# Windowed attention on one Trainium2 core: turned P·V product, vector-engine masks, a four-place ring for keys and values, and tiles written out

**Profile.** The page is one execution under the profiler, slowest core; times in us unless marked ns, Lnnn a source line. Parts: engine busy times, 40 slices in busy tenths (PEclk is TensorE's granted clock), DMA queues, the critical chain, the costliest instruction groups (busy, mean ns, idle before and its releaser), DMA issues.

```text
span 6176.1 us, 216239 instructions
## 1 busy us (share of the span) xinstructions
PE 5245.8 (85%) x94075; PEld 3810.3 (62%) x94075; DVE 3873.2 (63%) x6314; ACT 3212.9 (52%) x9540; POOL 1801.5 (29%) x1025
## 2 busy tenths in 40 slices
PE   6999987768888888888888887888888888888886
PEld 5777774446666566665666665666656666566664
DVE  3444446567676577775777756777657676576775
ACT  3444433345555455554655545555555555455552
POOL 0000000033333333332333323333233333333332
PEclk9999998989999999999999999999999999999998
DMA  1000000010000000000000001000000001000001
GB/s 44 0 0 0 0 14 0 0 32 27 27 27 27 29 27 27 27 27 26 27 27 27 26 26 30 27 27 27 30 23 27 27 27 37 16 27 27 27 27 45
DMA packets 69375, 144.78 MB, mean 23 GB/s; under 512 B 16604, under 2 KB 40864, under 8 KB 67360
## 3 DMA queue, kind: packets, MB, share of 16 engines
q1 hardware_dynamic: 68512, 131.95, 7.3%
HBM read 27.06 MB, written 4.19 MB: 5 GB/s over the span
## 4 chain that ended last, share of the span: by engine, by line
DVE 32%; PE 24%; issue 14%; ACT 13%; POOL 0%; ACTq 0%; DVEq 0%; DMA 0%; POOLq 0%; SPq 0%
ACT arena L1128 9%; PE ps L936 8%; DVE arena L1218 7%; DVE arena L1213 7%; DVE arena L1211 4%; DVE arena L1212 4%; PE ps L951 3%; ACT arena L1106 3%; PE ps L977 3%; DVE arena L1241 3%; DVE arena L1248 2%; PE ps L1088 2%; PE ps L1073 2%; PE ps L1074 2%; ACT arena L1118 1%
## 5 line engine op out<-in xcount | busy, mean ns | idle before, releaser
L1128 ACT ACTIVATE arena<-ps,arena 128x64 f32<-128x64 f32 x3072 | 1202.6, 433 | 264.1 <-DVE arena L1252 264.1
L929 PE MATMUL ps<-Wqkv,XS 128*128 128x512 f32 x2304 | 1207.5, 635 | 25.3 <-DVEq L136 22.5
L936 PE MATMUL ps<-ident,arena 128*128 128x128 f32 x3072 | 576.0, 357 | 509.3 <-DVE arena L1241 504.7
L969 PEld LDWEIGHTS ps<-arena 32*32 32x32 f32 x49152 | 766.1, 105 | 349.6 <-issue 347.5
L969 PE MATMUL ps<-arena 32*32 32x64 f32 x49152 | 860.0, 217 | 69.7 <-DVE arena L1258 34.9
L1248 DVE TENSOR_REDUCE arena<-ps 128x8 f32<-128x512 f32 x384 | 265.6, 692 | 977.8 <-PE ps L951 977.8
L936 PEld LDWEIGHTS ps<-ident,arena 128*128 128x128 f32 x3072 | 484.8, 185 | 570.7 <-DVE arena L1241 539.5
L865 POOL COPY X<-arena 128x128 f32<-128x128 f32 x192 | 55.6, 290 | 2537.8 <-DVE arena L1278 2537.8
L1128 ACT ACTIVATION_READ_ACCUMULATOR arena<-ps,arena 128x1 f32 x3072 | 716.7, 233 | 0.0
L1116 ACT COPY arena<-ps 128x1024 f32<-128x1024 f32 x192 | 194.6, 1013 | 976.4 <-PE ps L936 976.4
L855 POOL TENSOR_TENSOR arena<-arena,half 128x16 f32<-128x16 f32 x192 | 556.8, 2900 | 157.8 <-DVE arena L1222 157.8
(11 more groups left out here) (184 smaller groups left out, 8096.6 us busy)
## 6 DMA issues: line engine op xcount, KB each, us to landing
arena<-arena SPq DMA_DIRECT2D x192, 384.0 KB, 3.5
arena<-arena SPq DMA_DIRECT2D x192, 128.0 KB, 3.4
Wqkv<-in_L_ffn_Wqkv SPq DMA_DIRECT2D x7, 1536.0 KB, 6.5
Wo<-in_L_ffn_Wo SPq DMA_DIRECT2D x7, 512.0 KB, 6.9
X<-in_L_attn_x SPq DMA_DIRECT2D x4, 512.0 KB, 6.2
out_x<-X SPq DMA_DIRECT2D x8, 256.0 KB, 2.3
out_x<-arena SPq DMA_DIRECT2D x8, 256.0 KB, 2.3
W<-in_L_ffn_W SPq DMA_DIRECT2D x6, 341.0 KB
```

Of the source, the lines that this page charges most:

```text
L929: ins = nc.tensor.matmul(ps[:, 2 * j + c, :], XS[:, n * P:n * P + P], Wqkv[:, at], start=True, stop=True)
L936: ins = nc.tensor.transpose(banks(2 * j, 2)[:, c * P:(c + 1) * P], D_qk[:, j, c * P:(c + 1) * P], ident[:, :])
L969: ins = nc.tensor.matmul(ps[at, 6 + e, DH * c:DH * c + DH], D_pT[at, e, c, k, :], v[at, u, DH * h:DH * h + DH], start=(k == 0), stop=(k == 1))
L1128: ins = nc.scalar.activation(D_p[:, 64 * at:64 * at + 64], ps[:, 6 + e, 64 * c:64 * c + 64], ACT.Exp, bias=D_bias[:, at:at + 1], scale=D_r ...
```

**Starting point.**

| | before |
|---|---|
| median time of 3 runs, us (lowest to highest) | 6181.21 (6179.16 to 6193.03) |
| profiled execution, us | 6177.86 |
| its span, us | 6176.1 |
| mean granted TensorE clock, share of full | 0.93 |
| busy share: PE / PEld / DVE / ACT / POOL | 85% / 62% / 63% / 52% / 29% |

**Reference program.**

```python
HEADS = 16; DIM_HEAD = 64; WINDOW = 128          # x is (4, 1024, 128), float32
xn = _layernorm(x, ln_gamma, ln_beta)
q, k, v = jnp.split(xn @ w_qkv, 3, axis=-1)
...
bq = q.reshape(b, h, nw, w, d) * scale           # w = 128 queries of a window
bk = _look_around_kv(k.reshape(b, h, nw, w, d))  # the window before and this one: 256 keys
bv = _look_around_kv(v.reshape(b, h, nw, w, d))
mask = (bq_t < bq_k) | (bq_t > bq_k + w * LOOK_BACKWARD) | (bq_k < 0)
sim = jnp.einsum('bhwid,bhwjd->bhwij', bq, bk)
sim = jnp.where(mask, -jnp.finfo(sim.dtype).max, sim)
attn = jax.nn.softmax(sim, axis=-1)
out = jnp.einsum('bhwij,bhwjd->bhwid', attn, bv)
...
return out @ w_out
```

**Patch.** The P·V product is turned: V is the stationary operand, 64 columns wide, and the turned P moves, 128 columns wide, so that the output comes out turned, with the two heads of a pair on two halves of the partitions; the transposes of the output are gone. The rows of P are therefore divided by their sums before they are turned: one reciprocal and one multiplication of 128x1024 on VectorE in each round, in the place of one per tile. The masks, negated, are added by VectorE in the instruction that takes the row minimum of the negated scores and writes them to SBUF, one instruction per head; the exponential reads them from there. The products that wrote the masks into PSUM are gone. Keys and values have four places each, ScalarE takes one of the four copies of turned P, the copy of the tile's columns on GpSimd is gone, the last rounds of a tile are laid among the first of the next, and all 32 tiles are written out in the place of the hardware loop.

```diff
--- before.py
+++ after.py
@@ -233,220 +233,265 @@
 
 
         used[0] = 0
-        A_xcol_b = carve(2 * P).rearrange("p (u t) -> p u t", u=2)
+        RING = 4
         A_q = carve(PAIRS * P).rearrange("p (c t) -> p c t", c=PAIRS)
-        A_k = carve(PAIRS * 2 * P).rearrange("p (c u t) -> p c u t", c=PAIRS, u=2)
-        A_v = carve(2 * INNER).rearrange("p (u d) -> p u d", u=2)
+        A_k = carve(PAIRS * RING * P).rearrange("p (c u t) -> p c u t", c=PAIRS, u=RING)
+        A_v = carve(RING * INNER).rearrange("p (u d) -> p u d", u=RING)
         A_p = carve(2 * 4 * 256).rearrange("p (r j k) -> p r j k", r=2, j=4)
         A_pTb = carve(2 * 4 * 2 * P).rearrange("p (r j s q) -> p r j s q", r=2, j=4, s=2)
-        A_o = carve(INNER)
         A_oTb = carve(INNER).rearrange("p (c t) -> p c t", c=PAIRS)
         A_nmx = carve(HEADS)
         A_rs = carve(HEADS)
         A_rden = carve(HEADS)
-        a_xcol, a_q_ps, a_k_ps, a_v_ps = sem("a_xcol"), sem("a_q_ps"), sem("a_k_ps"), sem("a_v_ps")
-        a_q, a_k, a_v = sem("a_q"), sem("a_k"), sem("a_v")
-        a_sim, a_max, a_p, a_pT_ps, a_pT, a_pv = (sem("a_" + x) for x in ("sim", "max", "p", "pT_ps", "pT", "pv"))
-        a_rden, a_o, a_oT_ps, a_oT, a_y, a_z = (sem("a_" + x) for x in ("rden", "o", "oT_ps", "oT", "y", "z"))
-
...
+        def a_rounds(step):
+            for k in range(-1, T + 1):
+                step(k)
+        def a_slots(n):
+            return (0, RING - 1) if n % RING == 0 else (n % RING - 1, n % RING)
+        def score_banks(r):
+            return 6 if r % 2 == 0 else 4
         def a_tensor(pe):
-            pe.sem_inc(a_k_ps, 2)
-
-            def queries(u):
+            def queries(n):
+                if not a_inside(n):
+                    return
+                if n:
+                    pe.wait_ge(a_q, n)
+                    pe.wait_ge(a_max, 4 * n - 1)
                 for c in range(PAIRS):
-                    ins = nc.tensor.matmul(banks(6, 2)[:, c * P:(c + 1) * P], Wqkv[:, c * P:(c + 1) * P], A_xcol_b[:, u, :], start=True, stop=True)
+                    ins = nc.tensor.matmul(banks(6, 2)[:, c * P:(c + 1) * P], Wqkv[:, c * P:(c + 1) * P], XT[:, n * P:n * P + P], start=True, stop=True)
                 ins.then_inc(a_q_ps, 1)
 
-            def keys(u):
+            def keys(n):
+                if not a_inside(n):
+                    return
+                if n:
+                    pe.wait_ge(a_k, n)
+                if n >= 2:
+                    pe.wait_ge(a_z, n - 1)
                 for c in range(PAIRS):
-                    ins = nc.tensor.matmul(banks(2, 2)[:, c * P:(c + 1) * P], Wqkv[:, INNER + c * P:INNER + (c + 1) * P], A_xcol_b[:, u, :],
+                    ins = nc.tensor.matmul(banks(2, 2)[:, c * P:(c + 1) * P], Wqkv[:, INNER + c * P:INNER + (c + 1) * P], XT[:, n * P:n * P + P],
                                            start=True, stop=True)
                 ins.then_inc(a_k_ps, 1)
 
-            def vals(u):
+            def vals(n):
+                if not a_inside(n):
+                    return
+                if n:
+                    pe.wait_ge(a_v, n)
+                    pe.wait_ge(a_max, 4 * n)
                 for c in range(2):
-                    ins = nc.tensor.matmul(ps[:, 4 + c, :], A_xcol_b[:, u, :], Wqkv[:, 2 * INNER + 512 * c:2 * INNER + 512 * c + 512], start=True, stop=True)
+                    ins = nc.tensor.matmul(ps[:, 4 + c, :], XT[:, n * P:n * P + P], Wqkv[:, 2 * INNER + 512 * c:2 * INNER + 512 * c + 512], start=True, stop=True)
                 ins.then_inc(a_v_ps, 1)
 
...
+            def sims(n, r):
+                if not a_inside(n):
+                    return
+                if r == 0:
+                    pe.wait_ge(a_q, n + 1)
+                    pe.wait_ge(a_k, n + 1)
+                if r == 1:
+                    pe.wait_ge(a_v, n + 1)
+                if r >= 2:
+                    pe.wait_ge(a_max, 4 * n + r - 1)
+                lo = score_banks(r)
+                first, second = a_slots(n)
+                for c in range(2):
+                    for e in range(2):
+                        rows_ = slice(64 * e, 64 * e + 64)
+                        ins = nc.tensor.matmul(ps[:, lo + e, 256 * c:256 * c + 256], A_q[rows_, 2 * r + c, :],
+                                               A_k[rows_, 2 * r + c, first:second + 1:second - first, :], start=True, stop=True)
+                ins.then_inc(a_sim, 1)
+            def turn_p(n, r):
+                if not a_inside(n):
+                    return
+                pe.wait_ge(a_scaled, 4 * n + r + 1)
+                if n or r:
+                    pe.wait_ge(a_pT, 4 * n + r)
+                for j in range(4):
+                    for s in range(2):
+                        ins = nc.tensor.transpose(banks(0, 2)[:, (2 * j + s) * P:(2 * j + s + 1) * P],
+                                                  A_p[:, r % 2, j, s * P:(s + 1) * P], ident[:, :])
+                ins.then_inc(a_pT_ps, 1)
+            def pv(n, r):
+                if not a_inside(n):
+                    return
+                pe.wait_ge(a_pT, 4 * n + r + 1)
+                if r == 0:
+                    pe.wait_ge(a_v, n + 1)
+                    if n + 1 < T:
+                        pe.wait_ge(a_k, n + 2)
+                    if n:
+                        pe.wait_ge(a_z, n)
+                slots = a_slots(n)
+                for c in range(2):
+                    for s in range(2):
+                        for e in range(2):
+                            h = 4 * r + 2 * c + e
+                            ins = nc.tensor.matmul(banks(2, 2)[64 * e:64 * e + 64, (2 * r + c) * P:(2 * r + c + 1) * P],
+                                                   A_v[:, slots[s], DH * h:DH * h + DH], A_pTb[:, r % 2, 2 * e + c, s, :],
+                                                   start=(s == 0), stop=(s == 1))
+                ins.then_inc(a_pv, 1)
 
             def project_out(n):
+                if not a_inside(n):
+                    return
                 pe.wait_ge(a_oT, n + 1)
                 for c in range(PAIRS):
-                    ins = nc.tensor.matmul(ps[:, 0, 0:P], A_oTb[:, c, :], Wo[:, c, :], start=(c == 0), stop=(c == PAIRS - 1))
+                    ins = nc.tensor.matmul(ps[:, 2, 0:P], A_oTb[:, c, :], Wo[:, c, :], start=(c == 0), stop=(c == PAIRS - 1))
                 ins.then_inc(a_y, 1)
 
-            def step(n, u, first=False, last=False):
-                def sims(r):
-                    lo = 6 if r % 2 == 0 else 4
-                    m = mask_odd[:, None, :] if u else mask_even[:, bass.ds(n % TB // 2, 1), :]
-                    for e in range(2):
-                        nc.tensor.matmul(ps[:, lo + e, :], identb[:, :], m.to_broadcast([P, 2, 256]), start=True, stop=False)
-                    for c in range(2):
-                        for e in range(2):
-                            rows_ = slice(64 * e, 64 * e + 64)
-                            ins = nc.tensor.matmul(ps[:, lo + e, 256 * c:256 * c + 256], A_q[rows_, 2 * r + c, :],
-                                                   A_k[rows_, 2 * r + c, :, :], start=False, stop=(c == 1))
-                    ins.then_inc(a_sim, 1)
-
-                def turn_p(r):
-                    pe.wait_ge(a_p, 4 * n + r + 1)
-                    if r:
-                        pe.wait_ge(a_pT, 4 * n + r)
-                    else:
-                        pe.wait_ge(a_z, n + 1)
-                        apart(pe)
-                    for j in range(4):
-                        for s in range(2):
-                            ins = nc.tensor.transpose(banks(0, 2)[:, (2 * j + s) * P:(2 * j + s + 1) * P],
-                                                      A_p[:, r % 2, j, s * P:(s + 1) * P], ident[:, :])
-                    ins.then_inc(a_pT_ps, 1)
-
-                def pv(r):
-                    pe.wait_ge(a_pT, 4 * n + r + 1)
-                    for j in range(4):
-                        h = 4 * r + 2 * (j % 2) + j // 2
-                        for s in range(2):
-                            ins = nc.tensor.matmul(ps[:, 2 + h // 8, 64 * (h % 8):64 * (h % 8) + 64], A_pTb[:, r % 2, j, s, :],
-                                                   A_v[:, s, DH * h:DH * h + DH], start=(s == 0), stop=(s == 1))
-                    ins.then_inc(a_pv, 1)
-
-                pe.wait_ge(a_q, n + 1)
-                pe.wait_ge(a_k, n + 1)
-                sims(0)
-                pe.wait_ge(a_v, n + 1)
-                sims(1)
-                if not first:
-                    project_out(n - 1)
-
-                turn_p(0)
-                sims(2)
-                turn_p(1)
-                pv(0)
-                sims(3)
-                turn_p(2)
-                pv(1)
-                if not last:
-
-                    pe.wait_ge(a_xcol, n + 2)
-                    queries(1 - u)
-                turn_p(3)
-                pv(2)
-                pv(3)
-                if not last:
```

(207 more changed lines are left out.)

**Effect.** New time over old: 0.9624, so faster.

| | before | after |
|---|---|---|
| median time, us (lowest to highest) | 6186.59 (6179.16 to 6193.03, 4 runs) | 5953.72 (5951.33 to 5955.01, 4 runs) |
| profiled execution, its span, us | 6177.86, 6176.1 | 5952.60, 5950.8 |
| ratio to before, 95% interval | | 0.9624 (0.9607 to 0.9640) |
| one tile of the stage, us | 26.33 | 19.38 |

The kernel is 3.8% faster. From TensorE's first product to its last, the stage went from 857.2 to 635.7 us, 222 us of the 225 us between the two spans. The rest of the program has the same operations and took 5257.9 us before and 5255.0 us after.

What follows compares the result with a forecast made beforehand. TensorE was taken to bound the stage at 26.33 us a tile; 6.2 us of removed work less 1.1 for waits gave 5.1 us, times 32 tiles 163 us, so 6181 becomes 6018 us, 8 in 10 between 5985 and 6090.

Steps and rivals of the forecast that it cites:

- new waits: First attention stage: VectorE's added work fits under TensorE but not without waits, for which 1.1 us a tile is taken off.
- four rounds of mask products gone: On TensorE's path in each tile: mask products of 0.52 us in each of four rounds go, saving 2.1 us.
- transposes of the output gone: On TensorE's path in each tile: the transposes of the output go, saving 1.04 us.
- P·V product turned: TensorE's P·V product: records on alternating column halves overlap, about 0.066 us each against 0.115, saving 3.1 us a tile.
- VectorE's greater load: VectorE in each tile: from 11.6 to about 17.5 us, still under TensorE's 20 us.
- halves that do not overlap: Turned P·V product: if column halves don't overlap, only about 3 us a tile saved, near 6085 us; no separate chance.
- a chain that no longer hides: Minimum, exponential, scaling, transpose, copy no longer hidden behind TensorE: 28 us a tile, 6235 us; ending slower given 0.04.

**Why the prediction missed, by a gain larger than forecast.**

The prediction was 6018 us, 5985 to 6090. The kernel took 5953.72 us: faster, as forecast, but outside the range. The main cause of the gain is that TensorE, which bounds the first attention, has less to do in each of its 32 tiles: a tile went from 26.33 to 19.38 us. Of these 6.95 us, 6.05 are removed work: 2.90 by the turned P·V product, 2.11 by the mask products and 1.04 by the transposes of the output. Another 1.12 us, 0.80 and 0.32, are two waits of TensorE that went away; 0.23 us were lost again between other groups. With the mask products put back, the kernel took 6019.99 us, 66.3 us more, or 2.03 us a tile: TensorE had no slack. With all records of the P·V product sent to one half of the array's columns, it took 6063.53 us, 104 us above the same kernel with two halves; that kernel writes the second head of each pair over the first and so leaves out half of the output, with as many records of the same size. The transposes of the output and the two waits were not put back one by one; their shares are read from the traces.

**Point by point.** The prediction took 6.2 us of work off TensorE's path in a tile and gave 1.1 us back for new waits. Differences of start times in the two traces give this:

| in one tile, us | forecast | measured |
|---|---|---|
| four rounds of mask products gone | 2.1 | 2.11 |
| transposes of the output gone (1.04), with the wait behind them (0.32) | 1.04 | 1.36 |
| P·V product turned | 3.1 | 2.90 |
| projection, with the wait behind it | 0 | 0.80 |
| four groups of transposes of P, to the start of the group behind each | 0 | -0.23 |
| new waits | -1.1 | 0 |
| sum | 5.1 | 6.94 |

**The step that failed: the waits.** The prediction said that VectorE's greater load fits under TensorE, "but not without waits", and took off 1.1 us. That was a guess from VectorE's load, not read from any order of the chain. Two things were wrong with it.

First, no new wait came. After the change TensorE is busy 54.00 of 54 us. What hides the chain from minimum over exponential, scaling, transpose and copy is the order of the groups: the last ones of a tile lie among the scores of the next. With those moved back to the end of their own tile, so that the four groups of scores stand together, the kernel took 6058.94 us, 105 us more, and 2.86 us of waits in a tile appeared. The prediction had summed what was removed and what was added, and not that the order was changed as well. VectorE's load was also put too high, at 17.5 us a tile, where 14.9 was measured: each of the 16 masked minima lasts 0.42 us but the next starts after 0.345, and the copies and products of 1024 columns, 1.22 us long, follow each other in 1.14. With one more copy given to VectorE, 1.22 us a tile, the kernel took 8 us more, not the 39 us that it would have cost on the bound.

Second, two waits of before went away, and the prediction counted neither. This is the timeline of the kernel before, at the first mask product of two tiles that follow each other and behind the projection L301:

```profile
672.79 0.59 PE L309 MATMUL ps<-mask_odd,identb 128*128 128x512 bf16 x2 [0.32 <-ACT arena L385]
...
699.31 0.60 PE L309 MATMUL ps<-mask_even,identb 128*128 x2 [0.51 <-ACT arena L385]
```

```profile
411.65 2.05 PE L301 MATMUL ps<-Wo,arena 128*128 128x128 f32 x16
...
413.85 0.29 DVE L428 TENSOR_TENSOR X<-X,ps 128x128 f32 x1 [0.86 <-PE ps L301]
...
414.24 1.06 PE L326 MATMUL ps<-ident,arena 128*128 128x128 f32 x8 [0.54 <-issue]
```

The wait of 0.54 us is put down to "issue", time for which the profile shows no releaser. But the projection and the transposes of P shared PSUM bank 0, and the code has the transposes wait for the addition of the residual (L428), which ends at 414.14 us, just before they start at 414.24. After the change the projection goes to bank 2, and the transposes start 1.79 us after it in the place of 2.59: the 0.80 us of the table. The other wait, 0.32 us ahead of the first mask product, was for ScalarE's copy of the keys (L385): the product of the keys started only 3.1 us ahead of that mask product, and now it starts 8.5 us ahead of the scores. In every second tile this wait was 0.51 us, though the copy came no later; what the other 0.2 us are is open, and they are why tiles of 26.33 and 26.53 us alternated. No run moved only the bank or only the keys, so this part is read from traces and code. A hardware loop does not by itself make these waits: with the tiles in a loop of eight, ordinary tiles took 19.46 us with no wait.

Together, the 1.1 us that was wrongly deducted and the 1.12 us that went with the two waits, less 0.4 us by which other terms came out smaller, are what was missed: about 1.84 us a tile, 59 us of the 64. The 0.2 us of every second tile are 3 us more.

**The P·V product: nearly the right size, reason half right.** The prediction took 0.066 us a record, on the ground that records on alternating halves of the columns overlap. Measured was 0.064. The saving came out smaller all the same, 2.90 in the place of 3.1 us, in the main because the old product was counted by its busy time, 3.68 us for 32 records, where the group behind it starts after 3.52. With all records on one half, a round of 16 took 1.89 us in the place of 1.08 and the kernel 104 us more, so the overlap of the two halves is real and gains 0.8 us a round. But the alternation was not what it hung on: with the same halves in runs of four records the round took 1.08 us against 1.02, and the kernel 5959.65 us. The Trainium skill, in "TensorE: Matmul & The Clock Gate", Part 3 (Packing small matmuls — row/col tiling), says that matmuls at different tile positions run concurrently in the array; the trace agrees, with 1.89 us on one half against 1.02 on two, a factor of 1.85.

**The rivals of the prediction.** It named 6085 us for halves that do not overlap. The kernel with all P·V records on one half, at 6063.53 us, is that case. It named 6235 us, 28 us a tile, for a chain that no longer hides. With the four groups of scores standing together the chain did come out of hiding, and the tile took 22.70 us; how long it would be in the old order of groups with the new work, no run shows. The range reached twice as far to the slow side as to the fast one, although every doubt that it listed was about added waits and none about those that could go.

**What to carry to other kernels.**

When a change takes work off the bounding engine and lays the order anew, sum the waits that stand in the old trace as well as the work: each goes, stays or is replaced, and walk through the new order once with measured durations before any allowance is made. Do not deduct waits because a second engine gets fuller: here VectorE, busy for 77% of a tile, made TensorE wait for nothing, and a worse order with the same work cost 105 us. Count a short VectorE instruction by the distance to the next start, not by its length.

**What the hardware showed that was not expected.**

Products on the two halves of the array's columns ran side by side even when they came in runs of four on the same half: 1.08 us for 16 records, against 1.02 alternating and 1.89 on one half.

With the tiles in a loop of eight, TensorE stood still for 2.90 and 3.05 us where the loop turned, while in the two-tile loop of before TensorE's longest wait from 100 to 650 us was 0.6 us. Up to the end of the stop the granted clock was 1.00, the level of 2.4 GHz; when work began again, at 439.09 us, it was 0.50, the level of 1.2 GHz, until 442.4 us, and a group of eight score records took 2.01 us to the next group at 441.10, in the place of 1.06. With the stop and the slower clock, the tile with the turn took 24.02 us in the place of 19.46.

What fills the stop is not shown, but the trace points at the loading of instructions. In the loop of eight, eight transfers of the kind "instruction" start from 434.1 to 439.6 us, around the stop, and eight from 272.7 to 279.4 us, around the other one, against 15 in the 130 us from 300 to 430 us. In the loop of two tiles there is none at all from 140 to 890 us. With all tiles written out there are 52 in the 460 us from 140 to 600 us, and TensorE never waits. No run varied the length of the loop's body.
